# Differential attention scores: pairs of matmuls over two key halves of one map in place of two maps

**Profiler page.** One profiled execution on the slowest core, in us unless ns is written; L12 is line 12 of the kernel. 1 busy time (PEld: TensorE's weight loads), 2 busy tenths in 40 slices (PEclk: granted clock), 3 DMA queues, 4 the chain that ended last, 5 costly groups with the idle time before them and its releaser, 6 DMA issues. The chain is left out here.

```text
span 3505.0 us, 57494 instructions
## 1 busy us (share of the span) xinstructions
PE 3236.3 (92%) x17410; PEld 2586.9 (74%) x17410; DVE 2503.1 (71%) x3686; ACT 1951.7 (56%) x3427; POOL 1377.1 (39%) x2153
## 2 busy tenths in 40 slices
PE   8999995899999999999999997859999999999997
PEld 7888884577777777777777775648888888888876
DVE  6777775789999999999999896325555555555544
ACT  2222223777787777778778785214444444444434
POOL 0000000027676666666666666642222222222222
PEclk9999996999999999999999998989999999999999
DMA  6666665456656565656566565236777777777775
GB/s 251 224 224 229 224 225 164 121 146 162 165 153 172 146 175 145 173 151 167 161 157 166 154 167 160 100 97 191 202 207 206 210 218 217 212 211 208 213 245 204
DMA packets 339104, 641.55 MB, mean 183 GB/s; under 512 B 39008, under 2 KB 137888, under 8 KB 335024
## 3 DMA queue, kind: packets, MB, share of 16 engines
q1 hardware_dynamic: 301152, 574.51, 53.5%
q0 software_dynamic: 34112, 47.45, 7.4%
q10 hardware_dynamic: 3600, 16.78, 1.2%
HBM read 422.90 MB, written 215.94 MB: 182 GB/s over the span
## 5 line engine op out<-in xcount | busy, mean ns | idle before, releaser
L874 ACT ACTIVATE sh_plain_room<-att_ps_s,att_neg_max 128x1024 f32<-128x1024 f32 x512 | 570.3, 1115 | 149.4 <-DVE att_neg_max L986 133.7
L986 DVE TENSOR_REDUCE att_neg_max<-att_ps_s 128x1 f32<-128x1024 f32 x512 | 600.7, 1215 | 46.2 <-PE att_ps_s L759 44.8
L759 PE MATMUL att_ps_s<-sh_room 64*128 64x512 f32 x3072 | 435.0, 415 | 71.1 <-ACT sh_plain_room L874 36.5
L1074 POOL DMA_INDIRECT slots<-att_entry,att_slot x384 | 423.1, 1102 | 155.0 <-issue 99.9
L759 PEld LDWEIGHTS att_ps_s<-sh_room 64*128 64x128 f32 x3072 | 290.5, 189 | 176.4 <-issue 142.0
L928 DVE SCALAR_TENSOR_TENSOR sh_plain_room<-sh_plain_room,att_weight 128x1024 f32<-128x1024 f32 x256 | 346.6, 1354 | 9.1
L86 PE MATMUL exp_ps_ab<-sh_room 128*128 128x512 f32 x792 | 323.7, 409 | 13.8 <-DVE exp_z L220 6.5
L1597 POOL DMA_INDIRECT total<-exp_ye,exp_rows x64 | 106.9, 1671 | 560.6 <-ACT exp_ye L1466 447.6
L88 PE MATMUL exp_ps_ab<-sh_room 128*128 128x512 f32 x792 | 312.2, 394 | 0.0
L87 PE MATMUL exp_ps_ab<-sh_room 128*128 128x512 f32 x792 | 311.6, 393 | 0.0
L717 PE MATMUL att_ps_t<-att_ident,sh_plain_room 128*128 128x128 f32 x2048 | 289.7, 279 | 18.4 <-ACT sh_room L818 18.4
(11 more groups left out here) (281 smaller groups left out, 8153.9 us busy)
## 6 DMA issues: line engine op xcount, KB each, us to landing
sh_plain_room<-in_w_t SPq DMA_DIRECT2D x64, 1408.0 KB, 6.3
sh_room<-k_parts SPq DMA_DIRECT2D x260, 256.0 KB, 5.2
sh_room<-v_parts SPq DMA_DIRECT2D x64, 1024.0 KB
sh_room<-q_parts SPq DMA_DIRECT2D x260, 128.0 KB, 4.9
v_parts<-proj_v_out SPq DMA_DIRECT2D x64, 512.0 KB, 3.3
x_parts<-att_x_t SPq DMA_DIRECT2D x64, 512.0 KB, 2.9
sh_plain_room<-in_w_t SPq DMA_DIRECT2D x64, 512.0 KB, 4.2
sh_room<-x_parts SPq DMA_DIRECT2D x15, 2048.0 KB, 12.7
```

Of the source, the lines that this page charges most:

```text
L759: last = nc.tensor.matmul(ps_s[s][:, cols], q_buf[q % 2][rows, q_part, q_cols], k_buf[q % 2][rows, k_part, cols], start=m == 0, stop=m == 2)
L874: nc.scalar.activation(prob[s][i][:], ps_s[s][:], ACT.Exp, bias=neg_max[:, s, i : i + 1], accum_out=total).then_inc(exp_done[s], 1)
L986: nc.vector.tensor_reduce(neg_max[:, s, i : i + 1], ps_s[s][:], AX.X, ALU.max, negate=True).then_inc(max_done[s], 1)
L1074: nc.gpsimd.indirect_dma_start(slots, bass.IndirectOffsetOnAxis(ap=slot[four][:, c : c + 1], axis=0), entry[four][:, c, :], None, bounds_c ...
```

**Starting point.**

- median of 3 runs: 3503.94 us (3500.97 to 3511.85)
- span of the profiled execution: 3505.0 us
- TensorE busy: 3236.3 us (92%)
- VectorE busy: 2503.1 us (71%)
- ScalarE busy: 1951.7 us (56%)
- GpSimd busy: 1377.1 us (39%)
- exponentials (L874), 512: 570.3 us, 1115 ns each
- row maxima (L986), 512: 600.7 us, 1215 ns each

**Reference program.**

```python
q = apply_rope((x @ wq.T).reshape(b, t, 8, 64)); k = apply_rope((x @ wk.T).reshape(b, t, 8, 64))
v = (x @ wv.T).reshape(b, t, 4, 128)
scores = einsum('bhtd,bhsd->bhts', q, k) / SCALING
probs = softmax(scores).reshape(b, 4, 2, t, t)
diff = probs[:, :, 0] - lam * probs[:, :, 1]
attn = einsum('bhts,bhsd->bhtd', diff, v)
attn = attn * rsqrt(mean(attn * attn, -1) + EPS) * subln_weight
x = layernorm(x + attn.reshape(b, t, 512) @ wout.T)
x = layernorm(x + moe(x))   # 64 experts, 6 per token, and a shared network
```

**Patch.** The two halves of the partitions now hold the same map: rows 0 to 63 take q of the map with keys 0 to 511, rows 64 to 127 the same q with keys 512 to 1023. A pair of matmuls is thus the two key halves of one map. All six matmuls of map 0 come first, after a wait for exponential 0 alone, then the six of map 1 after a wait for exponential 1. q is loaded twice, into both halves, with a second pair of q buffers; the k loads carry half as many keys each, and there are 16 loads for each quad in place of 8. Room for the buffers comes from `wo_raw`, which now lies in the second half of `raw`; with it go a wait of ScalarE in the first batch, and a later release of the buffers of the shared network's sums.

```diff
--- before.py
+++ after.py
@@ -445,15 +445,16 @@
     DIFF, TURN, LOW, VALUE, BACK, SQUARE, OUT, GATE, ROUTE, HIT, PLACE, SLOT = 1, 2, 3, 6, 9, 10, 24, 28, 30, 31, 32, 36
     VALUE_TILES = [(0, 1, 2, 3), (4, 5, 6), (7,)]
     HALF_TILES = TILES // 2
-    LOADS_QK = 8
+    LOADS_QK = 16
     BIG = 1.0e6
     with Stage(nc, "att") as st:
 
         sizes = [2 * CHUNK] * 2 + [2 * SEQ] * 2 + [TILES * 2 * VD, TILES * CHUNK, TILES * CHUNK] * 2
         ends = list(itertools.accumulate(sizes))
         views = [sh.room[:, end - size : end] for end, size in zip(ends, sizes)]
-        q_buf = [views[i].rearrange("p (l c) -> p l c", l=2) for i in range(2)]
-        k_buf = [views[2 + i].rearrange("p (l c) -> p l c", l=2) for i in range(2)]
+        q_more = [st.sbuf(f"q_more{i}", [P, 2 * CHUNK], F32R) for i in range(2)]
+        q_buf = [[q.rearrange("p (l c) -> p l c", l=2) for q in (views[i], q_more[i][:])] for i in range(2)]
+        k_buf = [views[2 + i].rearrange("p (s l c) -> p s l c", s=2, l=2) for i in range(2)]
         v_buf = [views[4 + 3 * i].rearrange("p (t c) -> p t c", t=TILES) for i in range(2)]
         diff_hi = [views[5 + 3 * i].rearrange("p (t c) -> p t c", t=TILES) for i in range(2)]
         diff_lo = [views[6 + 3 * i].rearrange("p (t c) -> p t c", t=TILES) for i in range(2)]
@@ -480,7 +481,7 @@
         eps_mass = st.sbuf("eps_mass", [P, HEADS])
         eps_col = st.sbuf("eps_col", [P, HEADS])
         square_junk = st.sbuf("square_junk", [P, VD])
-        wo_raw = st.sbuf("wo_raw", [P, KD, DIM])
+        wo_raw = raw[:, 1].rearrange("p t h d -> p t (h d)")
         wo = [st.sbuf(f"wo_{part}", [P, KD, DIM], F32R) for part in ("hi", "lo")]
         subln_col = st.sbuf("subln_col", [P, 1])
         gate = [st.sbuf(f"gate_{part}", [P, KD, EXPERTS], F32R) for part in ("hi", "lo")]
@@ -646,12 +647,14 @@
 
             th, h, i = q // HEADS, q % HEADS, q % 2
             own = slice(th * CHUNK, th * CHUNK + CHUNK)
-            for s in range(2):
-                src = slice((2 * h + s) * FREQ, (2 * h + s + 1) * FREQ)
+            for half in range(2):
+                keys = slice(half * CHUNK, half * CHUNK + CHUNK)
                 for ri in range(2):
-                    at = s * HALF + ri * FREQ
-                    sp.dma_start(q_buf[i][at : at + FREQ].bitcast(F32), q_parts[b, :, ri, src, own].rearrange("l f t -> f l t")).then_inc(qk_in[i], DMA)
-                    sp.dma_start(k_buf[i][at : at + FREQ].bitcast(F32), k_parts[b, :, ri, src, :].rearrange("l f t -> f l t")).then_inc(qk_in[i], DMA)
+                    at = half * HALF + ri * FREQ
+                    for s in range(2):
+                        src = slice((2 * h + s) * FREQ, (2 * h + s + 1) * FREQ)
+                        sp.dma_start(q_buf[i][s][at : at + FREQ].bitcast(F32), q_parts[b, :, ri, src, own].rearrange("l f t -> f l t")).then_inc(qk_in[i], DMA)
+                        sp.dma_start(k_buf[i][at : at + FREQ, s].bitcast(F32), k_parts[b, :, ri, src, keys].rearrange("l f t -> f l t")).then_inc(qk_in[i], DMA)
 
         def load_v(sp, b, q):
             sp.dma_start(v_buf[q % 2][:].bitcast(F32), v_parts[b, q % HEADS].rearrange("(t p) c -> p t c", p=P)).then_inc(v_in[q % 2], DMA)
@@ -751,14 +754,13 @@
             q_cols = slice(t * P, t * P + P)
             for s in range(2):
                 wait_past(pe, exp_done[s], j)
-            for half in range(2):
-                cols = slice(half * CHUNK, half * CHUNK + CHUNK)
                 for m, (q_part, k_part) in enumerate(((0, 0), (0, 1), (1, 0))):
-                    for s in range(2):
-                        rows = slice(s * HALF, s * HALF + HALF)
-                        last = nc.tensor.matmul(ps_s[s][:, cols], q_buf[q % 2][rows, q_part, q_cols], k_buf[q % 2][rows, k_part, cols], start=m == 0, stop=m == 2)
-                        if half == 1 and m == 2:
-                            last.then_inc(s_done[s], 1)
+                    for half in range(2):
+                        rows = slice(half * HALF, half * HALF + HALF)
+                        last = nc.tensor.matmul(
+                            ps_s[s][:, half * CHUNK : half * CHUNK + CHUNK], q_buf[q % 2][s][rows, q_part, q_cols],
+                            k_buf[q % 2][rows, s, k_part, :], start=m == 0, stop=m == 2)
+                last.then_inc(s_done[s], 1)
 
         def pe_turn_heads(pe, b, jl):
             n, _, _ = tile(b, jl, OUT)
@@ -818,7 +820,7 @@
                     nc.scalar.copy(diff_lo[q % 2][:, HALF_TILES:, t * P : t * P + P], ps_t[:, HALF_TILES:, :]).then_inc(lo2_done, 1)
                 if mode == "first" and jl == QUADS:
                     act.wait_ge(weight_step, 1)
-                    nc.scalar.copy(wo[0][:], wo_raw[:]).then_inc(setup_act, 1)
+                    nc.scalar.copy(wo[0][:], wo_raw).then_inc(setup_act, 1)
                     nc.scalar.copy(gate[0][:], gate_raw[:]).then_inc(setup_act, 1)
                 if live(mode, jl, 0):
                     for s in range(2):
@@ -841,6 +843,8 @@
                 if piece == BACK % QT and live(mode, jl, BACK):
                     _, q = quad(b, jl, BACK)
                     act.wait_ge(back_done, quad(b, jl, BACK)[0] + 1)
+                    if mode == "first" and q == HEADS:
+                        act.wait_ge(weight_step, 2)
                     nc.scalar.copy(raw[:, q // HEADS, :, q % HEADS, :], ps_o[:].rearrange("p (t d) -> p t d", d=VD)).then_inc(raw_done, 1)
                 if live(mode, jl, SQUARE):
                     qn, q = quad(b, jl, SQUARE)
@@ -1019,6 +1023,9 @@
                 if k < TILES - 1:
                     par, t = (k + 1) // QT, (k + 1) % QT
                     pool_norm(pool, n + 1, par, t, STEPS * b + QT * HEADS * par + QT * (HEADS - 1) + t)
+                    if final and k == TILES - 2:
+                        pool.wait_ge(normed_done, TILES_ALL)
+                        pool.sem_inc(sh.z_free, TT)
                 elif not final:
                     pool_norm(pool, n + 1, 0, 0, STEPS * (b + 1) + QT * (HEADS - 1))
                 if early >= 1:
@@ -1084,7 +1091,7 @@
                 sp.dma_start(before_f[:], before_in).then_inc(consts_in, DMA)
                 load_qk(sp, 0, 0)
                 sp.dma_start(lam_in[:], lambdas.partition_broadcast(P)).then_inc(lam_loaded, DMA)
-                sp.dma_start(wo_raw[:], w_out.rearrange("(k p) n -> p k n", p=P)).then_inc(weights_in, DMA)
+                sp.dma_start(wo_raw, w_out.rearrange("(k p) n -> p k n", p=P)).then_inc(weights_in, DMA)
                 sp.dma_start(gate_raw[:], gate_t.rearrange("(k p) n -> p k n", p=P)).then_inc(weights_in, DMA)
                 sp.dma_start(subln_col[:], subln).then_inc(weights_in, DMA)
 
@@ -1165,7 +1172,6 @@
             @block.gpsimd
             def _(pool):
                 pool.sem_inc(entry_free, QT)
-                pool.sem_inc(sh.z_free, TT)
                 nc.gpsimd.memset(zeros[:], 0.0).then_inc(setup_pool, 1)
                 nc.gpsimd.memset(pow_col[:], -0.5).then_inc(setup_pool, 1)
                 nc.gpsimd.memset(eps_col[:], EPS).then_inc(setup_pool, 1)
@@ -1179,9 +1185,9 @@
                 pool.wait_ge(weights_in, 3 * DMA)
                 pool.wait_ge(setup_dve, SETUP_DVE)
 
-                nc.gpsimd.tensor_tensor(wo_raw[:], wo_raw[:], subln_col[:].unsqueeze(2).to_broadcast([P, KD, DIM]), ALU.mult).then_inc(weight_step, 1)
+                nc.gpsimd.tensor_tensor(wo_raw, wo_raw, subln_col[:].unsqueeze(2).to_broadcast([P, KD, DIM]), ALU.mult).then_inc(weight_step, 1)
                 pool.wait_ge(setup_act, 3)
-                nc.gpsimd.tensor_tensor(wo[1][:], wo_raw[:], wo[0][:].bitcast(F32), ALU.subtract).then_inc(weight_step, 1)
+                nc.gpsimd.tensor_tensor(wo[1][:], wo_raw, wo[0][:].bitcast(F32), ALU.subtract).then_inc(weight_step, 1)
                 nc.gpsimd.tensor_tensor(gate[1][:], gate_raw[:], gate[0][:].bitcast(F32), ALU.subtract).then_inc(weight_step, 1)
                 pool_norm(pool, 0, 0, 0, QT * (HEADS - 1))
                 pool_tiles(pool, 0, False)
```

**Outcome.** About level: a run takes 0.47% more time than it did.

| | before | after |
|---|---|---|
| median | 3504.36 us (3500.97 to 3511.85, 6 runs) | 3521.57 us (3515.23 to 3525.05, 6 runs) |
| ratio | | 1.0047, 95% interval [1.0033, 1.0062] |
| span of the profiled execution | 3505.0 us | 3518.3 us |
| TensorE busy | 3236.3 us | 3250.2 us |

What follows compares the result with a forecast made beforehand. The prediction took no single engine as the bound in attention's steady part, but TensorE, VectorE and ScalarE waiting on each other in a ring. Gains of 22 us (first batch) and 10 us (steady part) gave 3504 - 32 = 3472 us, range 3445 to 3499.

Steps and rivals of the forecast that it cites:

- TensorE's work stays the same: In attention: TensorE keeps twelve score matmuls in pairs, 1.66 us a step; only map 0's readiness and waits change.
- the ring of waits between the engines: In attention, TensorE, VectorE and ScalarE pass each tile round: scores, two row maxima, two exponentials, next scores.
- the other 52 us of TensorE's idle time: TensorE's idle time before the scores outside 900 to 2200 us, placed mostly in the first batch; whole program 71.1 us.
- about 0.7 us from each of 32 steps, 22 us: In attention's first batch, where little other work covers the engines' waits: a gain of 22 us over 32 steps.
- half of the 20.8 us, 10 us: In attention's steady part: 10 us gained from VectorE's 20.8 us of waits before the maxima, both engines being nearly full.
- I give it no time beyond a few us at the start: Doubled q loads, 0.5 MB more per head and half, 16 issues for 8: only a few us at the start.
- the way to slower that the forecast named as the strongest: Issues and smaller packets delay value loads and stores some 4 us; TensorE waits 0.6 us in 64 rounds; slower 0.09.

**Why the prediction was wrong.**

The forecast was 3472 us, within 3445 to 3499; measured were 3521.57 us, 17 us slower and not 32 us faster.

**The main cause of the slowdown.** The change shortened TensorE's program ahead of the batch loop by 24 instructions, and the loop's first instruction moved from place 2529 to 2505. Instructions reach TensorE in pieces, and there the top stands twelve instructions ahead of the edge of a piece. At each of the loop's six returns TensorE ran out of instructions twice, for 1.7 to 2.0 us at the jump and for 2.1 to 2.6 us after four matmuls, and the granted clock, full until then, fell to 1.2 GHz for 10.24 us. A return took 32.4 us on average, not 26.7: 34.2 us in all, more than the change won elsewhere. With 24 idle instructions ahead of the loop, 32 behind attention and nothing of the work changed, the same kernel took 3496.5 us, 0.9961 of the kernel before; with all 56 put behind attention it stayed at 3520.7 us, 1.0044. The unchanged kernel with its loop pushed to a place 256 behind 2505 got the same second pause at the same matmul, and its six returns grew by 31 us.

**How the 6 us of a return divide.** In runs of the changed kernel without the second pause, a return took 26.1 us at full clock and 30.0 to 30.1 us with a 10.24 us spell at the lower one. So the spell is worth 4 us, and the 2.3 us that are left of 32.4 are the length of the second pause (2.3 us on average). The first pause alone drops the clock too, but not always: at 10 of the 30 returns without a second pause, in five traces, and at all 18 with one, in three. At the changed kernel's first return the lower clock began only 0.3 us into the second pause, so there the first may have been enough.

**The Trainium skill** says on its page "Runtime: NRT & Kernel Launch", section "Instruction fetch mechanics", that instructions are refilled in blocks of 256 and that a taken branch to a target outside of what is held forces a fetch before execution goes on. The runs agree: a shift by 128 instructions took the second pause away, and one to 256 behind the bad place kept it. The trace's pieces of 16384 bytes on a queue of the kind "instruction", one of which lands 1.3 to 1.6 us before each second pause of the changed kernel ends, agree too. The Trainium skill calls the crossing of an edge mostly hidden. Twelve instructions behind a jump the pause was 1.9 to 2.8 us long here. Which instructions a piece holds was not recorded; the place of the edges is inferred from where the pause stood.

**The step "TensorE's work stays the same".** This step failed. The forecast counted the matmuls only and gave the waits' instructions no cost. The matmuls stayed the same, but 56 wait instructions went away, and with them the place of everything behind; that brought the second pause, 34.2 us over the six returns. The forecast read the six issue waits of the trace before (10.5 us, up to 1.9 us each) as part of the ring of waits between the engines; they were the jumps of the loop, one each, and no exponential had anything to do with them. It also put the other 52 us of TensorE's idle time mostly into the first batch's ring; 23.5 us of them were one wait, ahead of the very first scores, for the set-up.

**In the first batch "about 0.7 us from each of 32 steps, 22 us".** Right in size, 19.4 us, but not as a gain of each step, so the size is in part luck: 12.5 us of it came in the first seven steps, where the kernel before had steps of 6.7 us, and 6.9 us in the other 25, 0.3 us each. Its spell at the lower clock around the start lasted 61.4 us, that of the changed kernel 27.3 us. How much of the 12.5 us is the clock's is open: with the old order and the new traffic the first seven steps took 46.0 us as well (46.2 before), though there the long spell lasted 23.9 us and only short ones of 3.41 us followed. From 620 to 765 us, the rest of the batch, TensorE's waits for the exponential fell (us, times, longest; kernel before, then changed kernel):

```profile
PE att_ps_s L759 <- ACT sh_plain_room L874: 13.7, 9, 3.0
```

```profile
PE att_ps_s L760 <- ACT sh_plain_room L878: 2.9, 6, 0.8
```

With the order by maps but both waits in front, the first batch took 181.0 us, so the order gave about 11 us and the separate wait the rest.

**In the steady part "half of the 20.8 us, 10 us", of VectorE's waits.** Wrong: there was nothing, and 3.9 us were lost. VectorE's waits did go, and two of each four steps shrank from 6.1 to 5.8 us, but one stayed at 6.3 and the fourth grew from 5.8 to about 6.5. In that part ScalarE waits for the shift that GpSimd works out for another tile's norm (us, times, longest; 900 to 2200 us; kernel before, then the changed kernel with its loop moved back to 2529, which has no second pause to blur it):

```profile
ACT att_x L855 <- POOL att_shift L1014: 38.3, 52, 5.2
```

```profile
ACT att_x L859 <- POOL att_shift L1018: 67.2, 52, 5.2
```

ScalarE comes to that instruction earlier and waits the difference away. The pattern of steps belongs to the order by maps: it is there with both waits in front, and not there with the old order and the new traffic. That GpSimd's chain is what holds the period of four steps was read from this wait and not tested.

**Of the traffic, "I give it no time beyond a few us at the start".** Right. The old scores with the q loads doubled and 16 issues took 3506.7 us, 0.9998 [0.9983, 1.0012] of before, at a DMA share of 0.72 in place of 0.60. So the way to slower that the forecast named as the strongest, late value loads and stores, cost nothing there; the kernel was slower for a reason it did not name. (Its price, 0.6 us in each of 64 rounds, is 38 us, and 3472 + 38 is 3510 and not 3515; that 3521.6 lies near is chance.)

**What to carry to other kernels.**

When an edit adds or drops instructions ahead of a loop, its place in the instruction stream is part of the change: compare the "issue" waits behind each loop's top in both traces before judging the idea, and try a few idle instructions ahead of the loop. Here, of 56 idle instructions, 24 put ahead of the loop and not behind it turned a loss of 0.44% into a gain of 0.39%. Pauses of 2 us cost more than themselves on TensorE when the clock falls after them. And a wait that is removed between two engines that are 92 to 95% busy with other chains beside them should be counted as nothing until it is seen which chain has the same period.

**What the hardware showed that was not expected.**

- The jump back to a loop's top cost TensorE 1.6 to 2.1 us idle at each of the 48 returns traced, and 1.9 to 2.8 us more at the 18 where the top stood twelve instructions ahead of the edge of a piece of instructions; the pattern repeats every 256 instructions.
- Two pauses with 0.73 us of matmuls between them (1.9 and 2.1 us at one return) brought the lower clock at 18 of 18 returns, for 10.24 us in the changed kernel and 6.83 to 13.65 us in the kernel before with its loop moved; the pause at the jump alone brought it at 10 of 30, for 3.41 to 10.24 us.
- 232 increments of a semaphore ahead of TensorE's first matmul of the stage lengthened its wait there from 23.5 to 47.6 us, 128 of them to 31.6 us. An estimate from the two is 0.15 us for each increment, (47.6 - 31.6) / 104.
